# Layer 0 attention: exponentials on the score rows ahead of the transposes, in place of a maximum subtracted by a diagonal product behind them

### What does this kernel compute?

```python
q = (xn @ Wq + bq).reshape(B, S, H, dh)
k = (xn @ Wk + bk).reshape(B, S, H, dh)
v = (xn @ Wv + bv).reshape(B, S, H, dh)
p = (pe @ Wp).reshape(S, H, dh)
content = jnp.einsum('bihd,bjhd->bhij', q + u_bias, k)
pos = jnp.einsum('bihd,jhd->bhij', q + v_bias, p)
pos = _relative_shift(pos)
attn = jax.nn.softmax((content + pos) * scale, axis=-1)
head = jnp.einsum('bhij,bjhd->bihd', attn, v).reshape(B, S, Dm)
return head @ Wo + bo
```

### Which lines change?

Before, VectorE kept raw scores and their row maximum; TensorE transposed them and added a product of minus ones with a diagonal matrix of the row maxima (`peak`, made by GpSimd), and ScalarE took the exponential from PSUM into `pt`. After, VectorE keeps the negated scaled scores and their row minimum, ScalarE takes the exponential of each row block in place in SBUF with that minimum as bias, TensorE transposes the probabilities, and ScalarE (blocks 0 and 2) and VectorE (blocks 1 and 3) copy them from PSUM to `pt`. The diagonal, its product and their constants are gone.

```diff
@@ gpsimd
-                    for h in range(AH_):
-                        pool.wait_ge(sem["a_max_dve"], n(4 * h + 3))
-                        if h >= 2:
-                            pool.wait_ge(sem["a_st_pe"], n(4 * (h - 2) + 3))
-                        pool.tensor_tensor(peak[:, h % 2, :, :], identb[:].unsqueeze(1).to_broadcast([P, NB, P]),
-                                           mx[:, h % 2, :, 0:1].to_broadcast([P, NB, P]), ALU.mult).then_inc(sem["a_less_pool"], 1)
@@ scalar
-                    def a_exp(h, j):
+                    def a_exp(h, i):
+
+                        act.wait_ge(sem["a_min_dve"], n(4 * h + i))
+                        act.activation(scores[h % 2][:, i, :], scores[h % 2][:, i, :], ACT.Exp, bias=mx[:, h % 2, i, 0:1], scale=-1.0
+                                       ).then_inc(sem["a_exp_act"], 1)
+
+                    def a_turned(h, j):
+
                         act.wait_ge(sem["a_st_pe"], n(4 * h + j))
                         if h >= HG and h % HG == 0:
                             act.wait_ge(sem["a_pv_pe"], n(4 * (h // HG - 1) + j))
-                        act.activation(pt[:, h % HG, j, :], bank(4 + j % 2), ACT.Exp, scale=A_SCALE).then_inc(sem["a_exp_act"], 1)
+                        act.activation(pt[:, h % HG, j, :], bank(4 + j % 2), ACT.Copy).then_inc(sem["a_pt_act"], 1)
...
                         r, e = s_ + 3, s_ - 1
-                        if e >= 0:
-                            a_exp(e, 0)
                         if r < AH_:
                             a_ext(r, 0)
                         if e >= 0:
-                            a_exp(e, 1)
+                            a_turned(e, 0)
+                        if 0 <= s_ < AH_:
+                            a_exp(s_, 0)
                         if r < AH_:
                             a_ext(r, 2)
+                        if 0 <= s_ < AH_:
+                            a_exp(s_, 1)
                         if e >= 0:
-                            a_exp(e, 2)
-                            a_exp(e, 3)
+                            a_turned(e, 2)
                         if s_ >= 5 and s_ % HG == 1:
                             a_out((s_ - 5) // HG)
+                        if 0 <= s_ < AH_:
+                            a_exp(s_, 2)
                         if r < AH_:
                             a_ext(r, 4)
+                        if 0 <= s_ < AH_:
+                            a_exp(s_, 3)
@@ vector
-                        dve.tensor_tensor_reduce(scores[h % 2][:, i, :], bank(i % 2), shifted[h % 2][:, i, :], 1.0, NEG,
-                                                 ALU.add, ALU.max, mx[:, h % 2, i, 0:1]).then_inc(sem["a_max_dve"], 1)
+                        dve.tensor_tensor_reduce(scores[h % 2][:, i, :], bank(i % 2), shifted[h % 2][:, i, :], -A_SCALE, FAR,
+                                                 ALU.add, ALU.min, mx[:, h % 2, i, 0:1]).then_inc(sem["a_min_dve"], 1)
+
+                    def a_turned(h, j):
+
+                        dve.wait_ge(sem["a_st_pe"], n(4 * h + j))
+                        if h >= HG and h % HG == 0:
+                            dve.wait_ge(sem["a_pv_pe"], n(4 * (h // HG - 1) + j))
+                        dve.tensor_copy(pt[:, h % HG, j, :], bank(4 + j % 2)).then_inc(sem["a_pt_dve"], 1)
...
+                    for s_ in range(-3, AH_ + 1):
+                        r, e = s_ + 3, s_ - 1
+                        if 0 <= s_ < AH_:
+                            a_min(s_, 0)
                         if r < AH_:
                             a_ext(r, 1)
-                        if s_ >= 0:
-                            a_max(s_, 1)
-                            a_max(s_, 2)
+                        if 0 <= s_ < AH_:
+                            a_min(s_, 1)
+                        if e >= 0:
+                            a_turned(e, 1)
+                        if 0 <= s_ < AH_:
+                            a_min(s_, 2)
                         if r < AH_:
                             a_ext(r, 3)
-                        if s_ >= 0:
-                            a_max(s_, 3)
+                        if 0 <= s_ < AH_:
+                            a_min(s_, 3)
+                        if e >= 0:
+                            a_turned(e, 3)
@@ tensor
                     def a_turned(h, j):
-                        v = 4 * h + j
                         if j == 0:
-                            pe.wait_ge(sem["a_max_dve"], n(4 * h + 3))
-                        if v >= 2:
-                            pe.wait_ge(sem["a_exp_act"], n(v - 2))
+                            pe.wait_ge(sem["a_exp_act"], n(4 * h + 3))
+                        if h or j >= 2:
+                            pe.wait_ge(sem["a_pt_dve" if j % 2 else "a_pt_act"], n(2 * (h - 1) + 1 if j < 2 else 2 * h))
                         for i in range(NB):
-                            pe.matmul(bank(4 + j % 2)[:, blk(i)], scores[h % 2][:, i, blk(j)], ident[:], start=i == 0, stop=True,
-                                      is_transpose=True, skip_group_check=True)
-                        if j == 0:
-                            pe.wait_ge(sem["a_less_pool"], n(h))
-                        last = pe.matmul(bank(4 + j % 2), minusb[:], peak[:, h % 2, :, :].rearrange("p a c -> p (a c)"),
-                                         start=False, stop=True, skip_group_check=True)
+                            last = pe.transpose(bank(4 + j % 2)[:, blk(i)], scores[h % 2][:, i, blk(j)], ident[:])
                         last.then_inc(sem["a_st_pe"], 1)
```

More of the change, by code:

```diff
@@ L61 @@
     "a_pos_pe", "a_ext_act", "a_ext_dve", "a_written_0", "a_written_1", "a_read_0", "a_read_1", "a_content_pe",
-    "a_max_dve", "a_less_pool", "a_st_pe", "a_exp_act",
+    "a_min_dve", "a_exp_act", "a_st_pe", "a_pt_act", "a_pt_dve",
     "a_pv_pe", "a_ot_act", "a_on_pe", "a_rec_dve", "a_ctx_dve", "a_ct_pe", "a_ct_act", "a_wo_pe", "a_x_dve",
@@ L156, in build @@
         gm = sb("gm", [P, 3, NB])
-        peak = sb("peak", [P, 2, NB, P], BF16)
-        gt = peak[0:E].rearrange("p u a c -> p (u a c)").bitcast(F32)
+        gt = sb("gt", [E, S])
         v = sb("v", [P, NB, CH * CDH])
@@ L168, in build @@
         spill = nc.dram_tensor("spill", (SLOTS, P, NB, EXT), F32).ap()
-        minusb = sb("minusb", [P, P], BF16)
-        identb = sb("identb", [P, P], BF16)
         c_flat = pt[:].rearrange("p a b s -> p (a b s)")
@@ L265, in _ @@
                 pool.memset(half[:], -0.5).then_inc(setup_pool, 1)
-                pool.memset(minusb[:], -1.0).then_inc(setup_pool, 1)
                 pool.memset(pz[:], 0.0).then_inc(setup_pool, 1)
@@ L271, in _ @@
                 pool.memset(va[:], 0.0).then_inc(setup_pool, 1)
-                pool.wait_ge(setup_pool, 6)
+                pool.wait_ge(setup_pool, 5)
                 pool.memset(va[:, :, :, ADH:ADH + 1], 1.0).then_inc(setup_pool, 1)
@@ L277, in _ @@
                 first_rstd(pool, 1)
-                pool.wait_ge(setup_pool, 8)
+                pool.wait_ge(setup_pool, 7)
             @block.scalar
@@ L304, in _ @@
                 first_stats(dve, xin, 0)
-                dve.tensor_copy(identb[:], ident[:]).then_inc(setup_dve, 1)
                 dve.tensor_tensor(bqu[:], k["a_bq"][:], k["a_u"][:], ALU.add).then_inc(setup_dve, 1)
@@ L308, in _ @@
                 dve.tensor_tensor(hk[:], k["a_bk"][:], k["sel_k"][:].to_broadcast([P, G]), ALU.mult).then_inc(setup_dve, 1)
-                dve.wait_ge(setup_dve, len(SPLIT) + 2)
+                dve.wait_ge(setup_dve, len(SPLIT) + 1)
                 dve.tensor_tensor(hqu[:], bqu[:], k["sel_q"][:].to_broadcast([P, G]), ALU.mult).then_inc(setup_dve, 1)
@@ L312, in _ @@
                 first_norm(dve, xin, 0)
-                dve.wait_ge(setup_pool, 3)
+                dve.wait_ge(setup_pool, 2)
                 for g in range(G):
@@ L428, in a_read @@
                         if h >= 2:
-                            sp.wait_ge(sem["a_max_dve"], n(4 * (h - 2) + 3))
+                            sp.wait_ge(sem["a_min_dve"], n(4 * (h - 2) + 3))
                         sp.dma_start(shifted[h % 2], by_row(h % SLOTS)).then_inc(read[h % 2], 16)
@@ L603, in _ @@
                     act.wait_ge(sem["g_t_pe"], n())
-                    act.activation(gt, ps[0:E, 2, :], ACT.Copy).then_inc(sem["g_t_act"], 1)
+                    act.activation(gt[:], ps[0:E, 2, :], ACT.Copy).then_inc(sem["g_t_act"], 1)
                     for e in range(E):
@@ L705, in a_ext, with a_min @@
                         dve.tensor_copy(ext[:, h % 2, w * S:(w + 1) * S], bank(2 + (5 * h + w) % 2)).then_inc(sem["a_ext_dve"], 1)
-                    def a_max(h, i):
+                    def a_min(h, i):
                         if i == 0:
@@ L729, in _ @@
                     dve.tensor_tensor(x[:], xin[:], every_token("a_bo"), ALU.add).then_inc(sem["x_biased"], 1)
-                    for s_ in range(-3, AH_):
-                        r = s_ + 3
-                        if s_ >= 0:
-                            a_max(s_, 0)
```

(33 more changed lines are left out.)

### What did one profiled run look like?

One profiled execution on the slowest core, in us unless ns is written; L12 is line 12 of the kernel. 1 busy time (PEld: TensorE's weight loads), 2 busy tenths in 40 slices (PEclk: granted clock), 3 DMA queues, 4 the chain that ended last, 5 costly groups with the idle time before them and its releaser, 6 DMA issues. The chain is left out here.

```text
span 3082.0 us, 47441 instructions
## 1 busy us (share of the span) xinstructions
PE 2598.9 (84%) x17376; PEld 1483.3 (48%) x17376; DVE 1624.1 (53%) x4622; ACT 1620.4 (53%) x3308; POOL 854.4 (28%) x866
## 2 busy tenths in 40 slices
PE   3888979889788897988979889798888988888887
PEld 1445644456434563445534555345554455544554
DVE  3544835347453574536745366443664536654474
ACT  3545735357454574545635556445554555554654
POOL 2113611036110451114501154011540125311252
PEclk8898978889788998889978999788996999988998
DMA  5840027300372004810057000570006700076000
GB/s 195 290 157 1 1 83 284 133 1 1 114 286 100 1 1 163 292 45 1 1 182 288 29 1 1 212 284 4 1 1 224 274 1 1 2 266 233 1 1 4
DMA packets 102133, 320.91 MB, mean 104 GB/s; under 512 B 7016, under 2 KB 17904, under 8 KB 85232
## 3 DMA queue, kind: packets, MB, share of 16 engines
q1 hardware_dynamic: 101872, 317.54, 28.5%
HBM read 147.38 MB, written 170.13 MB: 103 GB/s over the span
## 5 line engine op out<-in xcount | busy, mean ns | idle before, releaser
L536 ACT ACTIVATE pt<-ps 128x512 f32<-128x512 f32 x512 | 306.3, 598 | 401.2 <-PE ps L1009 396.8
L714 DVE CUSTOM_DVE_ANT_0 v<-ps,work 128x512 f32<-128x512 f32 x512 | 343.8, 685 | 224.3 <-DMA work<-spill 145.0
L459 POOL TENSOR_TENSOR peak<-identb,mx 128x512 bf16<-128x512 bf16 x128 | 134.5, 1051 | 1009.1 <-DVE mx L714 937.5
L1005 PE MATMUL ps<-k_ident,v 128*128 128x128 f32 x2048 | 378.2, 313 | 6.5 <-DVE mx L714 6.2
L1005 PEld LDWEIGHTS ps<-k_ident,v 128*128 128x128 f32 x2048 | 242.5, 154 | 191.6 <-issue 102.3
L636 ACT ACTIVATE pt<-pt,mn 128x128 f32<-128x128 f32 (+3 forms) x512 | 279.6, 550 | 0.0
L994 PE MATMUL ps<-ks,qu 32*128 32x512 f16 x512 | 218.7, 430 | 57.9 <-DVE mx L714 57.5
L468 POOL TENSOR_TENSOR pt<-pt 128x512 f16<-128x512 f32 x128 | 148.3, 1158 | 414.7 <-ACT pt L615 414.7
L529 ACT ACTIVATE ext<-ps 128x512 f32<-128x512 f32 x384 | 228.6, 595 | 58.2 <-PE ps L983 41.1
L705 DVE COPY ext<-ps 128x512 f32<-128x512 f32 x256 | 176.5, 689 | 143.7 <-PE ps L983 74.3
L882 DVE CUSTOM_DVE_ANT_0 pt<-ps,k_mask_s 128x128 f32<-128x128 f32 (+3 forms) x512 | 227.6, 487 | 41.9 <-PE ps L1189 38.0
(11 more groups left out here) (221 smaller groups left out, 5346.1 us busy)
## 6 DMA issues: line engine op xcount, KB each, us to landing
spill<-ext SPq DMA_DIRECT2D x128, 1280.0 KB, 5.4
work<-spill SPq DMA_DIRECT2D x128, 1024.0 KB, 7.9
pt<-in_m_w SPq DMA_DIRECT2D x2, 2048.0 KB, 14.4
xin<-in_x SPq DMA_DIRECT2D x9, 256.0 KB, 7.8
out<-xo SPq DMA_DIRECT2D x9, 256.0 KB, 9.1
va<-in_c_wq SPq DMA_DIRECT2D x1, 512.0 KB, 3.4
va<-in_c_wqs SPq DMA_DIRECT2D x1, 512.0 KB, 4.2
work<-in_c_wk SPq DMA_DIRECT2D x1, 512.0 KB, 6.1
```

The costliest lines, as they stand in the source:

```text
L536: act.activation(pt[:, h % HG, j, :], bank(4 + j % 2), ACT.Exp, scale=A_SCALE).then_inc(sem["a_exp_act"], 1)
L714: dve.tensor_tensor_reduce(scores[h % 2][:, i, :], bank(i % 2), shifted[h % 2][:, i, :], 1.0, NEG, ALU.add, ALU.max, mx[:, h % 2, i, 0:1]) ...
L1005: pe.matmul(bank(4 + j % 2)[:, blk(i)], scores[h % 2][:, i, blk(j)], ident[:], start=i == 0, stop=True, is_transpose=True, skip_group_chec ...
```

### How long did it take before?

| what | value |
|---|---|
| median of 3 runs | 3075.59 us (3070.3 to 3094.64) |
| profiled execution, own time / span | 3083.84 us / 3082.0 us |
| mean granted TensorE clock | 0.885 |
| PE busy | 2598.9 us (84%) |
| VectorE busy | 1624.1 us (53%) |
| ScalarE busy | 1620.4 us (53%) |
| GpSimd busy | 854.4 us (28%) |
| DMA `spill<-ext` | x128, 1280.0 KB each, 5.4 us to landing |
| DMA `work<-spill` | x128, 1024.0 KB each, 7.9 us to landing |

### What was predicted before the run?

TensorE (busy 90.8 of 100 us) and the spill path were taken as close limits at 7.5 us a head. Of 1.7 us removed, 0.3 is kept; times 128 heads, 38 us: 3075.6 becomes about 3037 us, range 2975 to 3115.

### What happened to the run time?

Slower: a run takes 1.6% more time than it did.

The changed kernel takes 3125.82 us (median of 4 runs, 3122.31 to 3130.88) against 3076.31 us for the kernel before, a ratio of 1.0158 (95% interval 1.0116 to 1.0201). It is slower by 1.6%, and the time lies above the forecast range.

What follows compares the result with a forecast made beforehand.

Steps and rivals of the forecast that it cites:

- DMA floor: Layer 0's attention: spill write and re-read, 2.36 MB a head at 366 GB/s, need at least about 6.4 us a head.
- 1.7 us removed: TensorE in layer 0's attention: four 128x512 products a head go, 219.6 us busy in all; less comes back as matmuls overlap.
- boundary stalls: TensorE at each head boundary: first transpose waits for all four exponentials, about 1 us, in place of the wait on GpSimd.
- VectorE's fuller queue: VectorE in layer 0's attention: two added copies at 0.689 us take its reductions and copies from 4.1 to 5.5 us a head.
- 0.3 us a head kept: Layer 0's attention: net gain out of the 1.1 us between 7.5 and 6.4; times 128 heads, 38 us.
- ScalarE's and VectorE's load stays under the head's time: Layer 0's attention: with two added copies each, both engines stay under 7.5 us a head, projections' work on top.
- about 0.6: ScalarE: each of a head's four exponentials, now taken from SBUF and one step earlier, stays at about 0.6 us.
- The way to a slower kernel: Copies ahead of the last reduction and exponentials ahead of extension copies delay the spill loop 0.4 us a head: about 3127 us.

### Why was the prediction wrong?

The prediction forecast 3037 us, faster by 1.3%; the kernel got slower by 1.6%, 3125.8 us. The main cause is TensorE's clock. The removed 128x512 product was work on the engine that set the pace, and it was also part of what held that engine at 2.4 GHz. With the product left out of the kernel before and the order kept, the kernel took 3108.9 us, ratio 1.0079, mean granted clock 0.829 against 0.885. With a constant product put back into the changed kernel, ahead of each group of transposes, it took 3043.2 us, ratio 0.9878, clock 0.910 against 0.832.

- **What binds the stage.** The prediction named TensorE (busy 90.8 of 100 us) and the spill path (the write of the position scores to DRAM and their shifted re-read), with a DMA floor of 6.4 us a head. TensorE stands. The floor was not reached: in the steady part of the heads, from a turn's first to its last reduction, the changed kernel takes 983.2 us for 128 heads, 7.7 us each, and the one with the product back 900.3 us, 7.0 each. No run tested the spill path as a limit.
- **The step that failed: "Of 1.7 us removed, boundary stalls, VectorE's fuller queue and the unchanged DMA floor give most back. I estimate 0.3 us a head kept".** The sum had no term for the clock; it took TensorE's clock to stay as it was. In the stretches from each turn's first to its last reduction (941.1 us in all before, 983.2 us after) the time at 1.2 GHz went from about 273 to about 617 us. One slot of the pipeline, from one group of transposes to the next, takes 1.59 us at half clock and 0.91 us at full, so 1 - 0.91/1.59 = 0.43 of such time is lost, 148 us of these 344; at a factor of two it would be 172 us. The 1.7 us was also more than the product gives back: it is 219.6 us of busy time over 128 heads, and the prediction said that less would come back, with no size for it. At full clock the slot with the product takes 1.13 us, so its removal gives 0.22 us a slot, 0.9 us a head, 113 us in all. TensorE's idle time ahead of the heads' own matmuls (transposes, diagonal product, content and position products) grew from 121 us (6.5 + 57.9 + 19.4 + 26.6 + 10.8) to 155 us (97.5 + 18.8 + 24.0 + 15.1), 34 us more. Together that makes 148 - 113 + 34 = 69 us, beside 42.1 us measured in those stretches. The estimate has the sign and the order of size, and it is too high: it counts the half-clock time as all busy, while in 30 us at half clock TensorE was busy for 27.4. With that share, 0.91, the clock's term is 135 us and the sum 56 us; the other 14 us stay open.
- **The Trainium skill on this clock.** The page "TensorE: Matmul & The Clock Gate" of the Trainium skill, section "What's actually happening", says that the low clock is the default and that activity lifts it. The runs agree: removing work lowered the clock from 0.885 to 0.829, and adding work to the changed kernel raised it from 0.832 to 0.910. The same page of the Trainium skill, in "HAM oscillation — how this bites in real kernels", prices throttled time at a loss of one half, which would be the 172 us above; the slot measured here lost 0.43. That section's example is an engine that falls cold in waits for DMA. Here the longest stall shown in the rows of the changed kernel is 1.50 us, and a window of 30 us stood at 0.50 with TensorE busy for 27.4 of them.
- **Boundary stalls of about 1 us for the four exponentials.** The mechanism was right and the size near: 93.1 us of TensorE's idle time ahead of the transposes ended with an exponential, 0.73 us a head. Alone it did not cause the slowdown, since the kernel with the product put back has the same stall (82.8 us in all) and is 1.2% faster than the one before.
- **ScalarE's and VectorE's load stays under the head's time.** Right. With the four new copies of a head (two on each engine) cut to a quarter of their columns the two engines had 75 and 81 us less to do in the heads' stretches, and the stretches took 983.0 us instead of 983.2. One term was mis-sized: the exponential from SBUF takes 0.715 us, not "about 0.6".
- **The way to a slower kernel.** It had the right time, about 3127 us, from the wrong mechanism: a delayed spill loop. The reductions' wait for the re-read fell, from 145.0 to 46.4 us. That the time fits is luck.

The kernel with the product put back is faster than the one before mostly by its clock too. Its half-clock time in the heads' stretches is about 130 us against 273, at 0.43 some 61 us less; its slot at full clock is 1.08 us against 1.13, times 512 some 26 us less; TensorE's idle time ahead of the heads' own matmuls is 161 us (91.7 + 33.9 + 11.8 + 23.7) against 121, 40 us more. That makes 47 us less, beside 40.8 measured (941.1 to 900.3 us). These are estimates from the rows, as above.

What stays open: the rest of the slowdown. In the order of before the kernel without the product took 3108.9 us, in the new order 3125.8 us. The half-clock time is the same in both (about 611 and 617 us), and TensorE's idle time ahead of the heads' own matmuls is 132 us in the one (29.4 + 60.8 + 11.7 + 29.9) and 155 us in the other. That points to the stalls of the new order, but no run isolated them. Open is also why the clock with the dummy product is higher than before the change: the order, the place of the product and the wait for GpSimd differ all at once, and it was not tried whether the product works through its place ahead of the transposes or only through being there.

### What carries over to other kernels?

Before you credit work taken off TensorE, look at the granted clock of that very stretch: where it already moves between its two levels, removed work can lower the clock and cost more than it saves. Put a term for the clock into the sum, and find its size by the cheapest pair of runs, the product taken out alone and a dummy product put in. Here the removal cost time in the old order (3086.4 to 3108.9 us) and in the new one (3043.2 to 3125.8 us); the new order with a dummy product was 1.2% faster than the kernel before. Take the value of work on TensorE from the length of a whole slot with and without it, too: the product's busy time is 0.38 us at full clock, and the slot got 0.22 us shorter.

### What did the runs show of the hardware?

- A dummy 128x512 bf16 product of constants, ahead of each group of four transposes, made the kernel 2.6% faster (3125.8 to 3043.2 us, in different sets of runs); half-clock time in the heads' stretches went from about 617 to about 130 us.
- At full clock a slot of the pipeline took 0.91 us without the product, 1.13 us with it behind the transposes and 1.08 us with it ahead of them. At half clock it took 1.59 us without it and 2.02 us with it behind.
- ScalarE's 128x512 exponential took 598 ns from PSUM with constant scale and bias, and 715 ns in place in SBUF with a per-partition bias. The page "ScalarE: Activation LUTs" of the Trainium skill, section "What ACT_TABLE_LOAD costs", says that each pointer operand (a value read from SBUF for each partition) adds about 93 ns; the difference of 117 ns here agrees roughly, and no run separated the bias from the place of the operands.
